# Eleven of sixteen score units on split operands, two copies of the split keys, and mask rows made on GpSimd

## What was changed

In a pair of sequences eleven of the sixteen units now score on split operands, where eight did (all but the units 0, 6, 7, 8 and 9). The high and low keys have two copies, and the queries are split for four heads at a time into one of two copies, so ScalarE and VectorE may make them up to three or four units ahead. Mask rows are no longer made for all sequences, stored in DRAM and fetched: GpSimd makes each sequence's row from key numbers and its length. The order on VectorE and ScalarE inside a unit changes, and VectorE writes one tiny tile before the masking.

Between the stages, loads and constants of layer two are moved forward, and the first stage no longer ends with a wait for all its stores. The first product takes the weight chunks as they come. In layer two the map with the eight-fold weight runs as two fp32r passes instead of one float32 matmul, quantisation is done for gate and up apart, and the order on the engines is new.

```diff
-            def keep_mask(u):
-                if u != ROPED:
-                    return
-                sp.wait_ge(mask_step, 4)
-                sp.dma_start(dram["mask"], mask[:, :]).then_inc(mask_kept, 16)
 
...
-                sp.wait_ge(mask_kept, 16)
                 for g in range(BANKS):
                     sp.wait_ge(stored[g], stores_before(LAST + (BANKS if g == 0 else 0) + g))
-                sp.dma_start(keep["mask_rows"][0][:, :], dram["mask"][0:1, :].broadcast_to([P, KEYS])).then_inc(first_loaded, 16)
                 sp.dma_start(keep["v_new"][0][:, :], dram["v"][0].rearrange("i t w d -> (i t) (w d)")).then_inc(first_loaded, 16)
                 sp.dma_start(keep["k_seq"][0][:, NPP].rearrange("p h t -> p (h t)"), dram["k"][0, 0]).then_inc(first_loaded, 16)
                 sp.dma_start(keep["q_seq"][0].rearrange("p h f -> p (h f)"), dram["q"][0, 0]).then_inc(first_loaded, 16)
 
-            in_steps([(load_x, -3), (load_weights, 0), (load_wo, -2), (keep_mask, 0), (store, 5), (load_first_pages, 0), (load_first_rows, 9)])
-            for g in range(BANKS):
-                sp.wait_ge(stored[g], stores_before(STEPS + g))
-            sp.wait_ge(first_loaded, (2 * NPP + 4) * 16)
...
+            def load_raw(u):
+
+                i, at = divmod(u - RAW_FROM, 8)
+                if at or not 0 <= i < RAW_LOADS:
+                    return
+                dst, name = ((raw["wide"], "wide_t"), (raw["gate_up"][:, 0], "gate_t"), (raw["gate_up"][:, 1], "up_t"), (raw["down"], "down_t"))[i]
+                sp.dma_start(dst, io[name].rearrange("(k p) c -> p k c", p=P)).then_inc(raw_loaded, 16)
+
+            in_steps([(load_raw, 0), (load_x, -3), (load_weights, 0), (load_wo, -2), (store, 5), (load_first_pages, 0), (load_first_rows, 9)])
+            sp.wait_ge(raw_loaded, RAW_LOADS * 16)
+            sp.wait_ge(first_loaded, (2 * NPP + 3) * 16)
 
...
-                if t == 0:
+                if t == 0 and p:
                     pe.wait_ge(w_lo_made, (p + 1) * KT)
                 if p == 0:
                     pe.wait_ge(x_lo_made, u + 1)
@@ -310,10 +328,14 @@
                     wait(pe, v_kept, u + 1 - BANKS)
                 else:
                     pe.wait_ge(crossed_made, u - ROPED + 1 - BANKS)
-                for i, (xs, ws) in enumerate(((x_hi, lo), (x_lo, hi), (x_hi, hi))):
-                    for k in range(KT):
-                        ins = nc.tensor.matmul(proj[u % BANKS][:, :], xs[:, t, k, :], ws[:, k, :],
-                                               start=(i == 0 and k == 0), stop=(i == 2 and k == KT - 1))
+                three = ((x_hi, lo), (x_lo, hi), (x_hi, hi))
+                order = [(i, k) for i in range(3) for k in range(KT)] if u else [(i, k) for k in range(KT) for i in range(3)]
+                for i, k in order:
+                    if u == 0 and i == 0:
+
+                        pe.wait_ge(w_lo_made, k + 1)
+                    ins = nc.tensor.matmul(proj[u % BANKS][:, :], three[i][0][:, t, k, :], three[i][1][:, k, :],
+                                           start=((i, k) == order[0]), stop=((i, k) == order[-1]))
                 ins.then_inc(proj_done, 1)
 
...
+        SPLITS, KEYS_AHEAD, QUERIES_AHEAD = 2, 3, 4
+        WHOLE = (0, 6, 7, 8, 9)
...
-        k_hi = sb("k_hi", [P, KEYS], F32R)
-        k_lo = sb("k_lo", [P, KEYS], F32R)
-        q_hi = sb("q_hi", [P, P], F32R)
-        q_lo = sb("q_lo", [P, P], F32R)
+        k_hi = sb("k_hi", [P, SPLITS, KEYS], F32R)
+        k_lo = sb("k_lo", [P, SPLITS, KEYS], F32R)
+        q_hi = sb("q_hi", [P, 2, OG, P], F32R)
+        q_lo = sb("q_lo", [P, 2, OG, P], F32R)
...
+        split_units = [unit for unit in range(PAIR) if unit not in WHOLE]
+
         def is_split(unit):
 
-            return unit % 2 == 1
+            return unit % PAIR in split_units
 
         def split_count(tile, unit):
 
-            return tile * (UNITS // 2) + unit // 2
+            return tile * (UNITS // PAIR) * len(split_units) + unit // PAIR * len(split_units) + split_units.index(unit % PAIR)
+
+        def split_slot(unit):
+
+            return split_count(0, unit) % SPLITS
+
+        def splits_ago(unit, k):
+
+            at = split_count(0, unit) - k
+            return at // len(split_units) * PAIR + split_units[at % len(split_units)]
+
+        def group_heads(unit):
+
+            ours = [u for u in range(unit, unit + OG) if is_split(u)]
+            return ours[0] % OG, ours[-1] % OG + 1
 
         def group_count(tile, unit):
 
@@ -769,6 +837,15 @@
 
         def seq_of(tile, unit):
             return tile * BPT + unit // HK
+
...
-                sp.dma_start(mask[par][:, :], dram["mask"][b_at, :].broadcast_to([P, KEYS])).then_inc(k_loaded[par], 16)
...
+                nc.gpsimd.tensor_copy(length[:, (at + 1) % BPT:(at + 1) % BPT + 1], keep["seqlens"][:, bass.ds(b + 1, 1)]).then_inc(rows_set, 1)
                 for c in range(CH):
                     nc.gpsimd.indirect_dma_start(v_seq[par][:, c, :], None, values,
                                                  bass.IndirectOffsetOnAxis(rows_now[:, at, c:c + 1], 0)).then_inc(v_loaded[par], 16)
-
-            def split_queries(tile, unit):
-                if not is_split(unit):
-                    return
-                par, h, m = unit // HK % 2, unit % HK, split_count(tile, unit)
-                pool.wait_ge(q_hi_made, m + 1)
-                nc.gpsimd.tensor_tensor(q_lo[:, :], q_seq[par][:, h, :], q_hi[:, :].bitcast(F32), ALU.subtract).then_inc(q_lo_made, 1)
-
-            pipeline(pool, TILES, UNITS, [(split_queries, HK - 2), (load_values, HK // 2)])
+                nc.gpsimd.tensor_scalar(mask[par][:, 0:CACHE], keep["key_row"][:, :], length[:, at:at + 1], MASKED, ALU.is_ge, ALU.mult)\
+                    .then_inc(mask_made, 1)
+
+            def low_queries(tile, unit):
+                if unit % OG:
+                    return
+                par, h, slot = unit // HK % 2, unit % HK, unit // OG % 2
+                first, last = group_heads(unit)
+                pool.wait_ge(q_hi_made, group_count(tile, unit) + 1)
+                nc.gpsimd.tensor_tensor(q_lo[:, slot, first:last, :], q_seq[par][:, h + first:h + last, :],
+                                        q_hi[:, slot, first:last, :].bitcast(F32), ALU.subtract).then_inc(q_lo_made, 1)
+
+            pipeline(pool, TILES, UNITS, [(low_queries, HK - QUERIES_AHEAD), (load_values, HK // 2)])
+            pool.wait_ge(f_hi_made, 1)
+            nc.gpsimd.tensor_tensor(keep["folded_lo"][:, :, :], keep["folded"][:, 0:2, :], keep["folded_hi"][:, :, :].bitcast(F32), ALU.subtract)
 
...
+            def make_constants(tile, unit):
+                if not isinstance(tile, int) or tile:
+                    return
+                shape = [P, TILES, EXPERTS]
+                if unit == UNITS - 3:
+                    nc.vector.memset(w["magic"][:, :], ROUND_MAGIC)
+                    nc.vector.memset(w["minus_magic"][:, :], -ROUND_MAGIC)
+                    dve.wait_ge(experts_counted, 1)
+                    dve.wait_ge(lang_loaded, 16)
+                    nc.vector.tensor_copy(w["expert"][:, :], w["expert_i"][:, :]).then_inc(constant_step, 1)
+                    nc.vector.tensor_copy(w["lang"][:, :], w["lang_i"][:, :]).then_inc(constant_step, 1)
+                if unit == UNITS - 2:
+                    dve.wait_ge(constant_step, 2)
+                    nc.vector.tensor_tensor(w["bias"][:, :, :], w["lang"][:, :].unsqueeze(2).broadcast_to(shape),
+                                            w["expert"][:, :].unsqueeze(1).broadcast_to(shape), ALU.is_equal).then_inc(constant_step, 1)
+                if unit == UNITS - 1:
+                    dve.wait_ge(constant_step, 3)
+                    nc.vector.tensor_scalar(w["bias"][:, :, :], w["bias"][:, :, :], LANG_BIAS, None, ALU.mult)
 
...
             def await_scores(tile, unit):
 
                 par, n = unit // HK % 2, unit_count(tile, unit)
                 if unit % HK == 0:
-                    wait(dve, k_loaded[par], loads_into(tile, unit) * 16 * K_LOADS)
+                    wait(dve, mask_made, seq_of(tile, unit))
                 dve.wait_ge(scores_done, n + 1)
+                nc.vector.memset(tick[:, :], 0.0)
 
...
             def low_keys(tile, unit):
                 if not is_split(unit):
                     return
-                par, h = unit // HK % 2, unit % HK
+                par, h, slot = unit // HK % 2, unit % HK, split_slot(unit)
                 dve.wait_ge(k_hi_made, split_count(tile, unit) + 1)
-                keys = k_seq[par][:, :, h, :]
-                nc.vector.tensor_tensor(k_lo[:, :].rearrange("p (j t) -> p j t", t=PSIZE), keys,
-                                        k_hi[:, :].bitcast(F32).rearrange("p (j t) -> p j t", t=PSIZE), ALU.subtract).then_inc(k_lo_made, 1)
+                nc.vector.tensor_tensor(k_lo[:, slot, :].rearrange("p (j t) -> p j t", t=PSIZE), k_seq[par][:, :, h, :],
```

(197 more changed lines are left out.)

384 lines of the change are left out of this document (210 added, 174 removed).

## What the kernel has to compute

```python
q = rope(rmsnorm(x @ Wq.T)); k = rope(rmsnorm(x @ Wk.T)); v = x @ Wv.T      # 32 heads over 8 key heads, 128 wide
k_all = concat(k_cache[block_table], k); v_all = concat(v_cache[block_table], v)
valid = concat(arange(512) < cache_seqlens[:, None], ones(32))
probs = softmax(where(valid, q @ k_all.T / sqrt(128), -1e30))
x = x + (probs @ v_all @ Wo.T) @ ffn_weight                                  # -1, 0, 1, the rows repeated eight times
```

```python
base = x @ W.T; gates = top-2 softmax of (x @ Wr.T + language bias)
y = base + 2 * sum over experts of gates * (x @ A.T) @ B.T                   # 8 experts of rank 16
q, s = quantise(bf16(y) * inv)                                               # 127 steps, one scale per token
inter = clip(silu(q @ w_gate.T * s * s_wgate) * (q @ w_up.T * s * s_wup), -10, 10)
x = x + dequantised(quantise(bf16(inter)) @ w_down.T)
```

## The kernel as it stood

| what | value |
| --- | --- |
| median of three runs | 2109.02 us |
| profiled execution, its own time | 2105.82 us |
| its span | 2104.0 us |
| TensorE, VectorE, ScalarE, GpSimd busy | 97%, 72%, 72%, 39% |
| first scores start, last scores start | 626.0 us, 1882.8 us |
| TensorE busy in 0 to 60 us | 48.31 us |
| TensorE busy in 560 to 640 us | 68.66 us |
| TensorE busy in 1000 to 1400 us | 397.62 us |
| VectorE, ScalarE, GpSimd busy in 1000 to 1400 us | 292.44, 309.38, 145.63 us |
| TensorE busy in 1900 to 2104 us | 171.24 us |
| TensorE's wait for a weight chunk at the start | 10.8 us |
| DMA share in 1000 to 1400 us | 0.84 |

### One profiled run, no edit

How to read it: one execution, slowest core, us unless ns; L and a number is a source line. 1 busy time by engine, 2 the same in 40 slices (tenths; PEclk the granted TensorE clock), 3 DMA queues, 4 the chain that set the end, 5 groups by cost and what they waited for, 6 DMA issues and landing times. The chain is left out here.

```text
span 2104.0 us, 50124 instructions
## 1 busy us (share of the span) xinstructions
PE 2031.8 (97%) x14864; PEld 1813.3 (86%) x14864; DVE 1507.5 (72%) x4195; ACT 1524.7 (72%) x3858; POOL 817.9 (39%) x1084
## 2 busy tenths in 40 slices
PE   7999999999989999999999999999999999998897
PEld 5888888888868899999999999999999999986775
DVE  2578777777757777777776777776776776765876
ACT  4378888888877787787787787787787787773443
POOL 0066776766753333343333333343333333320000
PEclk9999999999999999999999999999999999999998
DMA  6744443333468878888888888888888888840111
GB/s 177 191 139 123 126 114 102 104 106 104 110 182 292 304 251 268 285 259 264 284 266 257 279 268 258 285 270 253 283 269 262 270 277 261 262 141 26 51 51 36
DMA packets 344660, 426.62 MB, mean 203 GB/s; under 512 B 32049, under 2 KB 279729, under 8 KB 344562
## 3 DMA queue, kind: packets, MB, share of 16 engines
q1 hardware_dynamic: 307312, 293.08, 46.5%
q0 software_dynamic: 36288, 132.14, 18.3%
q10 hardware_dynamic: 962, 0.25, 0.1%
HBM read 370.68 MB, written 54.67 MB: 202 GB/s over the span
## 5 line engine op out<-in xcount | busy, mean ns | idle before, releaser
L1064 PE MATMUL outs<-probs_t,v_seq 128*128 128x128 f32 x4096 | 548.8, 277 | 0.4 <-ACT heads L1003 0.4
L1064 PEld LDWEIGHTS outs<-probs_t,v_seq 128*128 128x128 f32 x4096 | 497.3, 192 | 10.9 <-ACT heads L1003 5.9
L863 POOL TENSOR_TENSOR q_lo<-q_seq,q_hi 128x128 fp32r<-128x128 f32 x256 | 167.9, 656 | 687.8 <-ACT q_hi L956 686.5
L963 ACT ACTIVATE probs_t<-cached_t 128x512 f32<-128x512 f32 x512 | 302.0, 590 | 159.6 <-PE cached_t L1045 159.2
L944 ACT ACTIVATE probs<-scored,top 128x544 f32<-128x544 f32 x512 | 382.4, 747 | 8.2 <-DVE top L888 7.9
L888 DVE CUSTOM_DVE_ANT_0 scored<-scores,mask_rows 128x544 f32<-128x544 f32 x512 | 361.3, 706 | 0.0
L1045 PE MATMUL cached_t<-ident,probs 128*128 128x128 f32 x2048 | 308.3, 273 | 1.1 <-ACT probs_t L963 1.1
L855 POOL DMA_INDIRECT v_seq<-in_v_cache,rows_now x252 | 258.0, 1024 | 81.7 <-issue 81.7
L1035 PE MATMUL scores<-k_seq,q_seq 128*128 128x288 f32 (+1 forms) x1024 | 282.8, 399 | 4.9 <-PEq L105 4.0
L894 DVE RECIPROCAL inverse<-total 128x1 f32<-128x1 f32 x512 | 83.7, 163 | 275.8 <-PE scores L1031 202.7
L1045 PEld LDWEIGHTS cached_t<-ident,probs 128*128 128x128 f32 x2048 | 246.0, 141 | 30.0 <-issue 4.2
(11 more groups left out here) (173 smaller groups left out, 3503.4 us busy)
## 6 DMA issues: line engine op xcount, KB each, us to landing
k_seq<-in_k_turned SPq DMA_DIRECT2D x1024, 128.0 KB, 2.6
q_kept<-staged SPq DMA_DIRECT2D x128, 256.0 KB, 2.3
q_seq<-q_kept SPq DMA_DIRECT2D x64, 512.0 KB, 5.7
mask_rows<-mask_rows_kept SPq DMA_DIRECT2D x64, 272.0 KB, 4.3
v_seq<-in_w_turned SPq DMA_DIRECT2D x48, 256.0 KB, 3.6
v_kept<-staged SPq DMA_DIRECT2D x128, 64.0 KB, 2.4
v_seq<-in_wo_turned SPq DMA_DIRECT2D x16, 512.0 KB, 4.0
k_kept<-staged SPq DMA_DIRECT2D x32, 256.0 KB, 2.3
```

The lines of the kernel that those rows point to most:

```text
L963: nc.scalar.activation(probs_t[:, unit % 2, 0:CH, :], cached_t[:, :, :], ACT.Copy).then_inc(cached_kept, 1)
L1064: ins = nc.tensor.matmul(outs[:, i, quad * P:(quad + 1) * P], v_seq[par][:, c, h * D:(h + 1) * D], probs_t[:, unit % 2, c, :], start=(c == ...
```

## Forecast, written ahead of the run

The prediction took TensorE to bound all three stages. Its terms, 22 - 5 + 14 + 10 + 6 + 4 + 5, gave a gain of 56 us and a forecast of 2053 us, between 2033 and 2078.

## Measured

Run time went up by 6.5%.

The changed kernel takes 2248.53 us (median; 2241.09 to 2251.45), the kernel before 2109.8 us: the ratio is 1.065, with a 95% interval of 1.0635 to 1.0665. The prediction was 2053 us, between 2033 and 2078.

What follows compares the result with a forecast made beforehand.

Steps and rivals of the forecast that it cites:

- the term of the mask rows: Attention: mask rows leave the DMA queues, which were not the limit, for GpSimd, which had room; gains nothing by itself.
- The strongest way to the other side: Attention: VectorE, slowed by GpSimd's masks, paces 352 split units by 0.4 us; 140 us loss, about 2190 us; chance of slower 0.04.
- 22 us for the 96 units that turn from float32 to split: Attention: TensorE's path gets 22 us shorter, 0.23 us for each of 96 units.
- 5 us of price: Attention: extra high and low keys, 63 and 86 us on ScalarE and VectorE, mostly hide behind deeper buffers; 5 us charged.
- The 0.23 us: Attention: gain per unit, from four float32 score matmuls at about 1.08 us against six split ones at about 0.85 us.
- The work of layer two, 30 us: Layer two: gains of 14 us (quantised tile), 10 us (constants made earlier) and 6 us (two fp32r passes).
- the two stage starts, 9 us: Kernel start: weight chunk wait shrinks by some 4 us; between projections and attention: 11 us without matmuls shrinks by some 5.
- the quantised tile: Layer two: TensorE waited 20.8 us for this tile; 14 us of it counted as gain.
- constants that are made earlier: Start of layer two: waits of 11.9 us and 2.9 us for constants; 10 us counted as gain.
- the row of 11.9 us: Start of layer two: a profiled wait of 11.9 us, taken as waiting for constants; part of the 10 us gain.
- the two fp32r passes: Layer two: two fp32r passes in sixteen tiles instead of float32 gain 6 us.
- The first wait for a weight chunk: Kernel start: 10.8 us of waiting for a weight chunk shrinks by some 4 us.

## Afterwards

### Why the prediction was wrong

**The main cause.** The mask row of each sequence came too late. GpSimd made it in 2.00 us behind the issue of four value gathers, which take 5.0 us, in the order of the program; the first masking of the sequence on VectorE waited for it 3.8 us on average at 60 of 63 sequences (228.9 us), and with the masking the next scores on TensorE, 146 us in all where it was 6.9. With that one instruction moved ahead of the gathers, and nothing else changed, the time fell from 2248.53 to 2068.63 us.

**The step that failed: the term of the mask rows, put at nothing because "GpSimd had room".** The price of the mask was judged by the room on GpSimd, which was busy for 39% of the span. It had room: it was idle 9.32 us before the low queries that stand ahead of one late row. What counts is when the row is asked for and what stands in front of it: low queries that wait for ScalarE, two copies and four gathers. From the start of the low queries to the finished row there pass 8.4 us (1218.29 to 1226.71), while the scores to be masked were done about 1224.4, so that masking could have begun some 2.5 us before it did (1226.93). The gathers' issue times (1.02 us each on average) stood on the page before; four of them and their gaps, put in front of a new operation with a deadline, was the sum that was left out.

**What the wait cost beyond itself.** With the row moved the attention shrank by 170 us (1431.6 us to 1261.5). TensorE's idle time in the stage fell by 120 us (148.9 to 28.6), nearly all of it waits for the masking (146.0 to 19.6). The other 50 us are busy time: the same 10,920 matmuls took 1283.09 us and then 1233.44, by the profile's modelled ends. They go with the clock: after a standstill of 3.18 us TensorE ran at 0.50 for some three microseconds, and the mean granted clock over the stage was 0.95 instead of 0.99 (0.04 of 1432 us is 57 us, near the 50). The Trainium skill, "TensorE: Matmul & The Clock Gate", Part 1, describes the clock as binary, 1.2 or 2.4 GHz. This trace agrees: the settled stretches show 0.50 and 1.00.

**The strongest way to the other side, VectorE pacing the split units with 140 us of loss.** It gave about 2190 us: the right sign, 58 us short, and for another reason. VectorE became idler, not fuller (281.99 against 292.44 of 400 us), and eight split units instead of eleven with the late row took 2304.76 us, not less. With the row in time the overload is there and small: TensorE's wait for the masking is 19.6 us with eleven and 4.4 us with eight.

**22 us for the 96 units that turn from float32 to split, and 5 us of price.** Measured with the row in time: 2072.56 us with eight split units in sixteen, 2068.63 us with eleven, 3.9 us net where 17 were forecast. TensorE's busy time in the stage fell by 17.2 us, 0.18 us for each of the 96 units and not 0.23, and its idle time rose by 14.2 us, in agreement with 15 us more of waiting for the masking; the price was put at a third of that. The 0.23 us came from two different measures: 1.08 us is the time of the four float32 matmuls up to their modelled end, 0.85 us that of the six split ones up to the start of what follows. Taken to the start of what follows in both, the scores of the kernel before last 0.92 us (1204.32 to 1205.24) and 0.83 us (1206.55 to 1207.38):

```profile
1205.24 0.60 PE L1045 MATMUL cached_t<-ident,probs 128*128 128x128 f32 x4
...
1207.38 0.60 PE L1045 MATMUL cached_t<-ident,probs 128*128 128x128 f32 x4
```

**The work of layer two, 30 us, and the two stage starts, 9 us.** As sums they came near, 33.1 us and 6.4 us; their parts did not. TensorE's wait for the quantised tile fell by 17.9 us (20.8 to 2.9), where 14 were counted. For constants that are made earlier 10 us were counted, but the row of 11.9 us was VectorE waiting until TensorE had ended the attention (its last matmuls there ended about 1897.0 us, VectorE went on at 1897.7), not for constants: from the start of the last masking to the first matmul of the wide map the time fell by 4.5 us (21.7 to 17.2). What the two fp32r passes, put at 6 us, and the new order on the engines gave of the rest no run separates. The first wait for a weight chunk shrank by 1.6 us (10.8 to 9.2), where 4 were counted.

So the rest of the forecast held as a sum: with the mask rows fetched as before the kernel took 2055.84 us, 0.9739 of the kernel before (0.9723 to 0.9756), where 2053 us was forecast for all of it. That it is so near is in part luck: by the profiled executions, 48 us apart, the attention stage gave 9.3 of 17 us, layer two 33.7 of 30, the two starts 5.6 of 9. The mask rows on GpSimd, made late, turned a gain of some 55 us into a loss of 139.

### What to carry to other kernels

An operation moved to an engine with idle time is priced by its deadline, not by the engine's busy share: add up what stands before it in that engine's order, with the waits of those instructions, and compare with the moment its reader is ready. A short operation that somebody waits for goes ahead of long issues that nobody waits for yet. When the engine that bounds a stage gets idler and no other gets full, look for the late producer at the stage's period (here one wait in eight units) before you count work.

### What the runs showed of the hardware that was not expected

The same operation, 128x512 float32 compared and multiplied in one instruction, took 2004 ns on GpSimd and 481 ns on VectorE: 4.2 times as long. The Trainium skill, "GPSIMD Engine Reference", section 4.1, calls one-input elementwise work on GpSimd "roughly line-rate"; for this operation, with one tensor and one column as inputs, the measurement says otherwise, and it decides.

A small operation of VectorE can end together with one of GpSimd, as if held by it. In the kernel after, the scaling of 32 columns took 0.71 us beside GpSimd's low queries and 0.24 us three microseconds later:

```profile
1207.99 0.98 POOL L951 TENSOR_TENSOR q_lo<-q_seq,q_hi 128x256 fp32r<-128x256 f32 x1 [3.92 <-ACT q_hi L1076]
1208.30 0.71 DVE L1000 TENSOR_SCALAR new_probs<-probs,inverse 128x32 f32<-128x32 f32 x1
...
1211.32 0.24 DVE L1000 TENSOR_SCALAR new_probs<-probs,inverse 128x32 f32<-128x32 f32 x1
```

It ended at 1209.01 us, 0.04 us after GpSimd's end at 1208.97; the same pair of operations ends 0.04 us apart at 1219.06 us and 0.03 us apart at 1231.56. The Trainium skill, "SBUF — State Buffer", section "SBUF: two separate sides", says that the two engines share a port pair, which GpSimd, or a VectorE operation that runs in a two-port mode or has two inputs in SBUF, holds for a whole instruction while the other blocks. These rows agree with such a hold, though none shows in which mode the scaling ran. At this place VectorE had room for it: it still stood idle 0.57 us before its next masking. What such holds cost in the whole kernel no run separates.
